# A ring of four banks shared by maxima and value products, and constants turned behind two out-products

### What does this kernel compute?

```python
# _L1_xattn_ref, 32 heads of 16
logits = jnp.einsum('bqhd,bkhd->bhqk', q, k) * scale
w = jax.nn.softmax(logits, axis=-1)
attn = jnp.einsum('bhqk,bkhd->bqhd', w, v)
attn = attn.reshape(b, n, N_HEADS * HEAD_DIM)
return attn @ Wout + bout
...
# reference
x = x + _L1_xattn_ref(_layernorm(x, axis=-1), ...)
x = x + _L1_ffn_ref(_layernorm(x, axis=-1), ...)   # router, LoRA experts: Wr, Ag, Au, Bd
```

### What does the change do?

In the attention stage a ring of four banks replaces three banks and the bank of the value products. A quarter uses five places of the ring: two maxima, a third, the value products of the quarter before, and the fourth maximum. Each quarter's value products are a result of their own: ScalarE copies each of them, the first of a group into `outT` and the others into `parts`, and GpSimd adds the parts to `outT`. The order of GpSimd's work is changed, the store of a group's rows waits for the last addition, and the shift rows are sent ahead of that store. `rinv_rows` has one buffer instead of two, the reciprocals come a quarter later, and the bias takes the place of rows that come late. In the head the transposes of the constants come behind the first two out-products of the second batch, the work of ScalarE and VectorE on them moves accordingly, and the statistics of the layer norm have memory of their own.

```diff
-        out_ps = ps("out", [P, S])
-        ring_ps = [ps(f"ring{i}", [P, S]) for i in range(3)]
+        ring_ps = [ps(f"ring{i}", [P, S]) for i in range(4)]
+        QUARTER = GROUP + 1
         def ring(g, q, h):
-            return ring_ps[((g - early.AHEAD) * KT * GROUP + q * GROUP + h) % 3]
+            c = (g - early.AHEAD) * KT + q
+            return ring_ps[(QUARTER * c + (0, 1, 2, 4)[h]) % 4]
+        def values_bank(c):
+            return ring_ps[(QUARTER * (c + 1) + 3) % 4]
...
+            def add_part(g, k):
+                n = (KT - 1) * g + k - 1
+                pool.wait_ge(part_copied, g * KT + k + 1)
+                wait_count(pool, part_added, n)
+                nc.gpsimd.tensor_tensor(outT[g % 2][:], outT[g % 2][:], parts[n % 2][:], ALU.add).then_inc(part_added, 1)
             for g in range(GROUPS):
+                if g:
+                    if g - 1 + AHEAD < GROUPS:
+                        split_shift(g - 1 + AHEAD)
+                    add_part(g - 1, 2)
                 if g < TILES:
-                    nc.gpsimd.tensor_tensor(x[:, g, :], x[:, g, :], bout[:], ALU.add)
+                    nc.gpsimd.tensor_tensor(x[:, g, :], x[:, g, :], bout, ALU.add)
                 elif g < TILES + DK:
                     split_weight(g - TILES)
+                if g:
+                    add_part(g - 1, 3)
                 if g >= 4 and g % 2 == 0:
                     scale((g - 4) // 2)
-                if g + AHEAD < GROUPS:
-                    split_shift(g + AHEAD)
+                add_part(g, 1)
+            add_part(GROUPS - 1, 2)
+            add_part(GROUPS - 1, 3)
             scale(PAIRS - 2)
             scale(PAIRS - 1)
...
             def store_out(g):
-                sp.wait_ge(out_copied, g + 1)
+                sp.wait_ge(part_added, (KT - 1) * (g + 1))
...
             def fetch_rinv(i):
-                wait_count(sp, out_done, i - 1)
+                wait_count(sp, out_done, i)
...
                     early.store_shift(sp, g + 1)
+                    early.send_shift(sp, g + 1, (g + 1) % RING)
                 if g:
                     store_out(g - 1)
-                if g + 1 < GROUPS:
-                    early.send_shift(sp, g + 1, (g + 1) % RING)
...
-                    wait_count(pe, max_read, (g - AHEAD) * KT * GROUP + q * GROUP + h - 2)
+                    c = (g - AHEAD) * KT + q
+                    if h < 2:
+                        wait_count(pe, max_read, (c - 1) * GROUP + h + 2)
+                    elif h == 2:
+                        wait_count(pe, part_copied, c - 1)
+                    else:
+                        pe.wait_ge(max_read, c * GROUP + 1)
...
             def values(g, k):
-                pe.wait_ge(exp_done, (g * KT + k) * 2 + 2)
-                if k == 0:
-                    pe.wait_ge(out_clear, 1)
-                    wait_count(pe, out_copied, g)
+                c = g * KT + k
+                pe.wait_ge(exp_done, 2 * c + 2)
+                pe.wait_ge(max_read, GROUP * min(c + 1, (GROUPS - AHEAD) * KT))
+                wait_count(pe, part_copied, c - 3)
                 for h in range(GROUP):
-                    last = nc.tensor.matmul(out_ps[h * PAD:h * PAD + VCOLS, :], ..., start=(k == 0), stop=(k == KT - 1))
+                    last = nc.tensor.matmul(values_bank(c)[h * PAD:h * PAD + VCOLS, :], ..., start=True, stop=True)
...
-            def copy_out(g):
-                act.wait_ge(out_ready, g + 1)
-                wait_count(act, out_stored[g % 2], DMA * (g // 2))
-                nc.scalar.activation(outT[g % 2][:], out_ps[:], ACT.Copy).then_inc(out_copied, 1)
+            def copy_part(c):
+                g, k = c // KT, c % KT
+                n = (KT - 1) * g + k - 1
+                act.wait_ge(part_ready, c + 1)
+                if k == 0:
+                    wait_count(act, out_stored[g % 2], DMA * (g // 2))
+                else:
+                    wait_count(act, part_added, n - 1)
+                to = outT[g % 2] if k == 0 else parts[n % 2]
+                nc.scalar.activation(to[:], values_bank(c)[:], ACT.Copy).then_inc(part_copied, 1)
             for g in range(GROUPS):
-                exponentials(g, 0, 0)
-                exponentials(g, 0, 1)
-                if g:
-                    copy_out(g - 1)
-                for k in range(1, KT):
+                for k in range(KT):
                     exponentials(g, k, 0)
                     exponentials(g, k, 1)
-            copy_out(GROUPS - 1)
+                    if g or k:
+                        copy_part(g * KT + k - 1)
+            copy_part(GROUPS * KT - 1)
...
         # the head, TensorE
-            pe.wait_ge(const_in, (3 + DK) * DMA)
-            for job in range(CONST_JOBS):
-                turn_const(job)
             for j in range(1, B + 2):
                 if out_now:
                     out_product(j, 0)
                     out_product(j, 1)
+                if j == 1:
+                    pe.wait_ge(const_in, (3 + DK) * DMA)
+                    for job in range(CONST_JOBS):
+                        turn_const(job)
```

More of the change, by code:

```diff
@@ L1894, in phase_rope_attention1 @@
         rinv = [sb(f"rinv{i}", [P, PAD]) for i in range(2)]
-        rinv_rows = [sb(f"rinv_rows{i}", [P, S]) for i in range(2)]
-        bout = sb("bout", [P, D])
+        parts = [sb(f"parts{i}", [P, S]) for i in range(2)]
+        rinv_rows = sb("rinv_rows", [P, S])
+        bout = wout.rows[:, TILES - 1, :]
         st_ps = [ps(f"st{i}", [P, 2, S]) for i in range(2)]
-        out_ps = ps("out", [P, S])
-        ring_ps = [ps(f"ring{i}", [P, S]) for i in range(3)]
+        ring_ps = [ps(f"ring{i}", [P, S]) for i in range(4)]
+        QUARTER = GROUP + 1
         def ring(g, q, h):
-            return ring_ps[((g - early.AHEAD) * KT * GROUP + q * GROUP + h) % 3]
+            c = (g - early.AHEAD) * KT + q
+            return ring_ps[(QUARTER * c + (0, 1, 2, 4)[h]) % 4]
+        def values_bank(c):
+            return ring_ps[(QUARTER * (c + 1) + 3) % 4]
         slot_set = [sem(f"slot_set{s}") for s in range(RING)]
         shift_in, SHIFTS, AHEAD = early.shift_in, early.SHIFTS, early.AHEAD
-        bout_in, out_clear = sem("bout_in"), sem("out_clear")
+        bout_in = sem("bout_in")
         max_ready, max_read = sem("max_ready"), sem("max_read")
@@ L1911, in phase_rope_attention1 @@
         scores_ready, exp_done = sem("scores_ready"), sem("exp_done")
-        out_ready, out_copied = sem("out_ready"), sem("out_copied")
+        part_ready, part_copied, part_added = sem("part_ready"), sem("part_copied"), sem("part_added")
         rinv_made, out_done = sem("rinv_made"), sem("out_done")
@@ L1935, in scale @@
                 pool.wait_ge(rinv_in[i % 2], DMA * (i // 2 + 1))
-                nc.gpsimd.tensor_tensor(raw_rows(i), raw_rows(i), rinv_rows[i % 2][:], ALU.mult).then_inc(out_done, 1)
+                nc.gpsimd.tensor_tensor(raw_rows(i), raw_rows(i), rinv_rows[:], ALU.mult).then_inc(out_done, 1)
             def split_shift(g):
@@ L1984, in fetch_rinv @@
                 sp.wait_ge(rinv_stored[i % 2], DMA * (i // 2 + 1))
-                wait_count(sp, out_done, i - 1)
-                sp.dma_start(rinv_rows[i % 2][:], rinv_dram[i].rearrange("(h c) n -> h (c n)", c=HD).unsqueeze(1)
+                wait_count(sp, out_done, i)
+                sp.dma_start(rinv_rows[:], rinv_dram[i].rearrange("(h c) n -> h (c n)", c=HD).unsqueeze(1)
                              .to_broadcast([2 * GROUP, HD, S])).then_inc(rinv_in[i % 2], DMA)
             sp.dma_start(wout.raw, io["L1_xattn_Wout"].rearrange("(k p) n -> p k n", p=P)).then_inc(wout.loaded, DMA)
-            sp.dma_start(bout[:], io["L1_xattn_bout"].rearrange("(a n) -> a n", a=1).to_broadcast([P, D])).then_inc(bout_in, DMA)
+            sp.dma_start(bout, io["L1_xattn_bout"].rearrange("(a n) -> a n", a=1).to_broadcast([P, D])).then_inc(bout_in, DMA)
             sp.wait_ge(slot_set[3], 2)
@@ L2044, in maxima @@
                         pe.wait_ge(kqv_in[s], (g // RING + 1) * LOADS * DMA)
-                    wait_count(pe, max_read, (g - AHEAD) * KT * GROUP + q * GROUP + h - 2)
+                    c = (g - AHEAD) * KT + q
[5 more added lines that the diff above has]
+                        pe.wait_ge(max_read, c * GROUP + 1)
                     early.maximum(nc, g, s, q, h, ring(g, q, h)).then_inc(max_ready, 1)
             def values(g, k):
-                pe.wait_ge(exp_done, (g * KT + k) * 2 + 2)
-                if k == 0:
-                    pe.wait_ge(out_clear, 1)
-                    wait_count(pe, out_copied, g)
+                c = g * KT + k
+                pe.wait_ge(exp_done, 2 * c + 2)
+                pe.wait_ge(max_read, GROUP * min(c + 1, (GROUPS - AHEAD) * KT))
+                wait_count(pe, part_copied, c - 3)
                 for h in range(GROUP):
[L2057 to L2060, removed]
```

(28 more changed lines are left out.)

### What does the profiler show before the change?

One profiled execution on the slowest core, in us unless ns is written; L12 is line 12 of the kernel. 1 busy time (PEld: TensorE's weight loads), 2 busy tenths in 40 slices (PEclk: granted clock), 3 DMA queues, 4 the chain that ended last, 5 costly groups with the idle time before them and its releaser, 6 DMA issues. The chain is left out here.

```text
span 1693.3 us, 24518 instructions
## 1 busy us (share of the span) xinstructions
PE 1571.1 (93%) x8240; PEld 1157.2 (68%) x8240; DVE 1055.8 (62%) x1917; ACT 748.4 (44%) x1168; POOL 481.4 (28%) x474
## 2 busy tenths in 40 slices
PE   6987789999968978999999979899999999999998
PEld 5776689999956754333333346678888888888886
DVE  5877733222238978999999945655555557454446
ACT  5654323333225435777777753443333332323232
POOL 1120023323226862122211023242233233333332
PEclk8999789999988988999999989999999999999999
DMA  8995326654245765555555421452333345422221
GB/s 278 340 342 212 106 82 229 240 200 158 81 172 171 252 182 146 123 127 127 129 124 129 105 66 80 168 180 86 128 99 118 127 177 204 163 93 70 72 69 50
DMA packets 127896, 254.17 MB, mean 150 GB/s; under 512 B 49232, under 2 KB 63184, under 8 KB 119072
## 3 DMA queue, kind: packets, MB, share of 16 engines
q1 hardware_dynamic: 121536, 232.16, 42.9%
q0 software_dynamic: 6240, 20.45, 3.7%
HBM read 284.02 MB, written 102.63 MB: 228 GB/s over the span
## 5 line engine op out<-in xcount | busy, mean ns | idle before, releaser
L1356 DVE TENSOR_REDUCE early_top<-r_ring 128x1 f32<-128x512 f32 x480 | 300.1, 680 | 24.2 <-PE r_ring L1365 20.8
L2094 ACT ACTIVATE r_probs<-r_st 128x1024 f32<-128x1024 f32 x256 | 247.7, 1022 | 72.9 <-PE r_st L2032 71.9
L48 PE MATMUL f_bank<-late_xnT,late_weights 128*128 128x512 f32 x1056 | 252.5, 392 | 0.0
L48 PEld LDWEIGHTS f_bank<-late_xnT,late_weights 128*128 128x128 f32 x1056 | 196.7, 188 | 41.0 <-issue 0.7
L2864 DVE TENSOR_TENSOR attn_rows<-attn_rows,f_bank 128x512 f32<-128x512 f32 x132 | 90.8, 688 | 193.9 <-PE f_bank L48 130.8
L48 PE MATMUL m_bank<-w_place,m_xT 128*128 x936 | 168.4, 329 | 3.0 <-DVE m_xT L1247 3.0
L48 PEld LDWEIGHTS m_bank<-w_place,m_xT 128*128 128x128 f32 x936 | 153.6, 190 | 6.8 <-issue 3.6
L2858 ACT ACTIVATE attn_rows<-f_bank 128x512 f32<-128x512 f32 x132 | 78.9, 598 | 178.9 <-PE f_bank L56 124.4
L1365 PEld LDWEIGHTS r_ring<-early_slots 48*128 48x128 f32 x352 | 59.0, 184 | 128.9 <-DVE early_top L1356 123.9
L3069 POOL TENSOR_TENSOR wout_split<-attn_rows,wout_split 128x512 fp32r<-128x512 f32 x66 | 85.6, 1297 | 187.0 <-ACT wout_split L3045 187.0
L1365 PE MATMUL r_ring<-early_slots 48*128 48x512 f32 x352 | 130.6, 448 | 6.6 <-DVE early_top L1356 0.3
(11 more groups left out here) (342 smaller groups left out, 2730.5 us busy)
## 6 DMA issues: line engine op xcount, KB each, us to landing
w_place<-expert_split SPq DMA_DIRECT2D x72, 1408.0 KB
w_place<-expert_split SPq DMA_DIRECT2D x36, 1024.0 KB
late_w_dram<-late_weights SPq DMA_DIRECT2D x11, 1920.0 KB, 6.3
expert_split<-w_place SPq DMA_DIRECT2D x10, 1408.0 KB, 9.0
w_place<-expert_split SPq DMA_DIRECT2D x36, 384.0 KB
late_weights<-late_w_dram SPq DMA_DIRECT2D x11, 1024.0 KB, 5.1
late_weights<-late_w_dram SPq DMA_DIRECT2D x11, 896.0 KB, 4.8
early_slots<-y_rows SPq DMA_DIRECT2D x16, 512.0 KB, 6.5
```

Source lines behind the costliest of these rows:

```text
L48: last = nc.tensor.matmul(out, l, r, start=(i == 0), stop=(i == len(passes) - 1))
L1356: return nc.vector.tensor_reduce(self.top[g % 2][:, q, h:h + 1], bank[:], AXIS_X, ALU.max, negate=True)
L2094: nc.scalar.activation(probs[k][:, 2 * pair:2 * pair + 2, :], st_ps[pair][:], ACT.Exp, scale=SCALE).then_inc(exp_done, 1)
```

### What were the times without the change?

| what | us |
|---|---|
| median of three executions | 1695.37 |
| the profiled execution, its own time | 1694.99 |
| the profiled execution, its span | 1693.3 |
| TensorE busy | 1571.1 |
| VectorE busy | 1055.8 |
| ScalarE busy | 748.4 |
| GpSimd busy | 481.4 |

### Faster or slower?

Slower: a run takes 0.61% more time than it did.

The changed kernel takes 1707.76 us (median of six runs, 1702.66 to 1709.58) beside 1696.42 us for the kernel before: 1.0061 times the time, 95% interval 1.0043 to 1.0079. By this ratio it is slower by about 10 us where 14 us less was forecast. The profiled execution took 1709.58 us, its span is 1707.8 us against 1693.3 us.

The account below looks back on a forecast made before the run. The prediction took the attention loop across three banks to bound the kernel. From 1695.4 us it took 13 us for the loop, added 5 for the stage's end and took 6 for the head: 1681 us, range 1671 to 1693.

Parts of the forecast that it names:

- The three-bank loop bounds the kernel: Attention loop: a 2.68 us quarter has VectorE waiting 0.21 us for TensorE's last maximum; four banks save 0.1 us a quarter.
- VectorE alone should set the pace: Attention loop with four banks: the third maximum no longer waits for a bank's release; 0.4 to 0.5 us a group saved.
- the sum: Whole kernel: 1695.4 - 13 + 5 - 6 = 1681 us, for attention loop, end of the attention stage and head.
- 13 us were to be gained in 30 groups: Attention loop: 0.4 to 0.5 us a group saved, about 13 us over the 30 groups that still have maxima.
- The strongest way to the other side: Attention loop: output's store waits for additions, next shift rows arrive late; 0.25 us a group, 1702 us; slower given 0.11.
- Its first step: Attention loop, way to a slower kernel: the output's store now waits for GpSimd's additions; no size of its own.
- Three more copies a group on ScalarE hide in the loop: Attention loop: four copies of 0.60 us a group instead of one stay just under the pace, at 2.5 us a quarter.
- The forecast's 2.5 us a quarter: ScalarE in the attention loop: two exponentials, about 1.9 us, with a copy take 2.5 us a quarter.
- 4.9 us were forecast to be lost: End of attention stage: six more copies cost 3.6 us, the last two GpSimd additions delay a store by 1.3 us.
- The head saves 6 us: Head: two out-products of 3.1 us each fill TensorE's wait for the constants, 1003.71 to 1009.76; 6 us saved.

### Why was the prediction wrong?

The main cause of the measured outcome: in every second group the shift rows come late to TensorE. The maxima of a group go through DRAM before its scores can start: VectorE turns them (a transpose), the DMA queue stores them in DRAM, and once this shift store has landed it sends them back as shift rows. In the changed kernel this way, from the turn to the issue of the send, takes 7.2 us instead of 3.7 us in those groups, and a group takes 11.45 us on average instead of 10.69 us: 27 groups cost 20.7 us more, although a quarter of a group that does not wait fell from 2.68 to about 2.42 us. Two things lengthen the way. The store of a group's output now stands behind the send instead of ahead of it, and the fetch of a pair's rows, next in the queue in every second group, waits for that store to land (19.5 us in 300 us of the loop, 0.2 us before); the loads and the shift store are issued late behind it. And the shift store, 16 KB, takes 5.3 us from its issue to the send, behind the loads' traffic, where it took 2.0 us with narrower loads. With the fetch moved one group later and nothing else waiting for it, a group took 10.66 us and the kernel 0.9958 of the time before; with the loads cut to a quarter of their bytes and the order kept, a group took 9.97 us and the kernel 0.9845 of the time before.

GpSimd's additions, for which the output's store now also has to wait, did not delay it in the loop: each of 26 stores was issued 0.04 or 0.05 us behind the send, 0.7 to 9.5 us after its last addition. No run put the store back ahead of the send with four banks.

Point by point:

- The three-bank loop bounds the kernel, and four banks let it run faster: right, and by more than said. The forecast gave 0.1 us a quarter; unheld quarters gained about 0.26 us, 1.0 us a group, as VectorE's four reductions then follow each other without a gap, 2.42 us a quarter.
- "VectorE alone should set the pace": this step failed. It holds only in groups that nothing holds back, where VectorE was busy for 10.00 of 10 us. In every second group the way of the shift rows through DRAM, which the sum put at nothing, set the pace. Where 13 us were to be gained in 30 groups, 27 of them lost 20.7 us and the three before them gained 5.0 us: 15.6 us of loss.
- The strongest way to the other side, given 11%, was the right one in the main: the output's store goes behind the shift rows, the fetch and the loads slip, the next shift rows come late, 0.25 us a group, 1702 us. Its first step, that the store waits for the additions, cost nothing in the loop. In the trace it was 0.77 us a group. What the forecast left out was that the slipped loads also hold up the landing of the small store, and that the clock falls behind a stall: over 680 to 940 us it was granted 0.93, and the value products behind one stall of 2.94 us took 1.91 instead of 1.05 us at the 1.2 GHz level. The clock's share of the loss was not measured by itself; the nine quarters that ran at 0.50 to 0.69 behind a stall took some 10 us more than unheld ones, by their start times.
- Three more copies a group on ScalarE hide in the loop: right, but only just; with narrow loads a group took 9.97 us with all of them in place, and in unheld groups ScalarE was busy for 9.93 of 10 us. The forecast's 2.5 us a quarter would have been over the 2.42 us that VectorE needs; in the trace the copies of such quarters start 2.39 to 2.45 us apart. In the last two groups and the chain behind them 4.9 us were forecast to be lost, and 4.1 us were, between the last shift store and the head.
- The head saves 6 us, as two out-products fill the wait for the constants: right in the mechanism, and partly by luck in the number. The head's stretch, up to the out-products behind the first router, is 5.9 us shorter. With the head's part of the change alone the kernel took 0.9949 of the time before, 8.6 us less, and the stretch was 10.2 us shorter: the two out-products took 5.72 us at a granted clock of 1.00. In the whole change they took 8.52 us at 0.64, behind a standstill of TensorE of 4.48 us at the attention stage's end, which was 2.50 us with the head's part alone. The forecast had neither of these clocks in it.

The rest of the 14.5 us between the two spans: the changed kernel's execution is 3.4 us ahead at group 1's turn, and it is 4.1 us longer behind the first router; nothing here ties these two to the change. The 5.0 us that it gains from group 1's turn to group 4's (32.5 against 37.5 us) go with the four banks: the six kernels with four banks took 30.6 to 34.8 us there, the two with three banks 37.2 and 37.5 us.

That a queue of its own did not shorten the landing was tested: issued by ScalarE 0.2 us behind the turn, the shift store still needed 6.0 us to the send in the slower groups, and the kernel took 0.9998 of the time before (the whole change 1.0061). The Trainium skill (DMA: Bandwidth & Descriptors, section Queues, rings and completion order) states that a DMA's semaphore increment is a strongly ordered write, which lands only after every earlier write from the same DMA engine, across its queues. This trace agrees with that: changing the queue did not shorten the landing, and taking bytes from the loads did, from 5.3 to 2.0 us. No run here tells this ordering from a plain sharing of the engines' rate.

What stays open: how the loss divides between the late issue and the landing. No run kept all bytes and had both the store and the loads out of each other's way, so that the 9.67 us of an unheld group were not reached with full loads.

### What carries over to other kernels?

When a change shortens a loop, look up the longest way that must fit into one turn of it, through DRAM above all, and compare it with the new length, not the old: here it had no part in the pace at 10.7 us and set it at 9.7 us. In a queue that issues in order, a wait holds up every transfer behind it, so ask of each transfer that changes its place what the queue issues next, what that waits for, and who needs it: here the output's store moved behind the send, and the fetch behind it then waited about 1.7 us for it to land. Another queue alone did not let a small transfer land sooner, at 6.0 us against 5.3; to issue it ahead of the bulk traffic is the next thing to try, and no run here did so.

### What did the runs show of the hardware?

A store of 16 KB took, from its issue to the send that waits for it, 2.0 us where the eight loads ahead of it brought 192 KB, 3.5 us in the slower groups of the kernel before, and 5.3 us where loads of 768 KB and rows of 256 KB had been issued just ahead of it; from another engine's queue, beside the same loads, it took 6.0 us. The DMA engines' mean busy share was only 0.53 over 680 to 940 us of the changed kernel, and 0.57 in the kernel before, so the mean says nothing of these landings. The DMA view of 833 to 848 us shows it, 40 slices of 0.375 us in tenths: the engines are full from about 837.5 to 841.6 us and nearly idle from 844 to 846.5 us, and the store issued at 839.47 us releases the send at 845.38 us, over a microsecond behind the end of the traffic.

```profile
DMA  0020100008259999999999987644420000002980
```
